# Flamingo layer kernel: rotation tables dropped, keys rotated first, low halves regrouped

### Which function is being tuned?

```python
def xattn(q, k, v, q_norm_w, k_norm_w, w_out):
    q = rms_norm(q, q_norm_w); k = rms_norm(k, k_norm_w)      # split in heads of 32
    q = q * cos + rotate_half(q) * sin
    k = k * cos + rotate_half(k) * sin
    attn = softmax(where(causal, q @ k.T / sqrt(32), -1e30))
    return (attn @ v) @ w_out.T

def ffn(x, A, B, W, bias):
    vecs = einsum('arh,bsh->bsar', A, x)
    _, idx = top_k(norm(vecs), 4)
    routes = one_hot(idx).sum(-2) / 4
    v = einsum('bsa,bsar->bsr', routes, vecs)
    return x @ W.T + bias + einsum('bsa,ajr,bsr->bsj', routes, B, v)

x = x + tanh(g_xattn) * xattn(layernorm(x), ctx, ctx, ...)
x = x + tanh(g_ffn) * ffn(layernorm(x), A, B, W, bias)
```

### Which lines change?

- `tables` goes, with the tables `q_cos`, `q_sin`, `k_cos`, `k_sin`. The norm weight is now multiplied in with the mean's subtraction, and the row's scale in with the sine and the cosine, by instructions with a scalar and a second tensor. This holds for every batch.
- In the opening the keys are rotated, transposed and split before the queries. Their halves lie in `k_norm` and `k_rope`.
- In the step of batch 0 the keys of batch 1 are rotated first, and the low halves of its keys and queries are taken between the quotients of batch 0.
- Each weight matrix has its own room and is loaded by one DMA ("o" and "a" first, "w" and "b" after the first queries' stacking); the low half lies where the matrix arrived. VectorE splits the pieces of "o" and GpSimd all ten others.
- Norm weights, cosines and constants are loaded from ScalarE's queue, and half of the first queries are stacked from there.

```diff
-        stage = [x_out[...], spread[...], ..., x_res[...]]
+        for k, s in w_shape.items():
+            at = (nc.sbuf_base + 31) // 32 * 32
+            w_in[k] = sb(f"w_{k}_in", s)
+            w_lo[k] = nc.alloc_sbuf_tensor_at(f"w_{k}_lo", [P, *s], F32R, offset=at)
...
 def rotate_queries(n, t, part, after, behind=None):
-    dve.tensor_scalar(normed, x_next[:, t, :], aggr[:, t, 0:1], rms[:, 0, t:t + 1],
-                      ALU.subtract, ALU.mult)
+    dve.scalar_tensor_tensor(out=normed, in0=x_next[:, t, :], scalar=aggr[:, t, 0:1], in1=qw_b[:, :],
+                             op0=ALU.subtract, op1=ALU.mult)
     for s in range(2):
-        dve.tensor_tensor(halves(product, s), halves(normed, 1 - s), halves(q_sin[:, t, :], s), ALU.mult)
+        dve.scalar_tensor_tensor(out=halves(product, s), in0=halves(normed, 1 - s), scalar=scale,
+                                 in1=turn, op0=ALU.mult, op1=ALU.mult)
...
-    dve.tensor_tensor(out, heads(normed), heads(q_cos[:, t, :]), ALU.mult)
-    dve.tensor_tensor(out, out, heads(product), ALU.add)
+    dve.scalar_tensor_tensor(out=each, in0=each, scalar=scale, in1=turn, op0=ALU.mult, op1=ALU.mult)
+    dve.tensor_tensor(out, heads(normed), heads(product), ALU.add)
...
 # VectorE, opening
-    tables(dve, "q_tables", HEADS, qw_b, q_cos, q_sin)
+    rotate_keys(n, None)
+    rotate_queries(n, 0, 0, False, "k_roped")
+    rotate_queries(n, 0, 1, False)
+    low_keys(n)
+    rotate_queries(n, 1, 0, False)
+    rotate_queries(n, 1, 1, False)
+    low_queries(n, 0)
+    low_queries(n, 1)
+    ...
+    for c in range(2):
+        split_lo(dve, c)
...
 # VectorE, step of batch 0
+    maxima_of(i, range(0, HEADS))
+    row_statistics(n)
+    statistics(n)
+    ...
+    rotate_keys(n, None)
+    rotate_queries(n, 0, 0, True, "k_roped")
+    ...
+    inverse_sums(i, 0)
+    quotient(i, 0)
+    low_keys(n)
+    quotient_lo(i, 0)
+    inverse_sums(i, 1)
+    quotient(i, 1)
+    low_queries(n, 0)
+    quotient_lo(i, 1)
+    low_queries(n, 1)
+    residual(i, None)
...
 # GpSimd, opening
     root(0)
-    tables(pool, "k_tables", KV, kw_b, k_cos, k_sin)
-    split_lo(pool, 0)
-    split_lo(pool, 1)
     for g in range(KV):
         stack_keys(pool, g, f"first_keys{g}")
-    split_lo(pool, 4)
+    for c in range(2, 6):
+        split_lo(pool, c)
     root(1)
...
 # GpSimd, step of batch 0: after the selects
-    for c in range(len(stage), len(W_PIECES)):
+    for c in range(6, 9):
         split_lo(pool, c)
...
+    root(n + 1)
+    for c in range(9, len(W_PIECES)):
+        split_lo(pool, c)
```

More of the change, by code:

```diff
@@ L159, in build @@
         q_hi, q_lo = vecs[:, 0:CHUNKS, :], vecs[:, CHUNKS:ROUTES, :]
-        k_hi, k_lo = roped[:, 0, 0:SEQ], roped[:, 0, SEQ:2 * SEQ]
+        k_hi, k_lo = (k[:, :, :].rearrange("p t c -> p (t c)") for k in (k_norm, k_rope))
         spread = sb("spread", [ROUTES, SEQ], BF16)
@@ L170, in build @@
         v_lo = sb("v_lo", [SEQ], F32R)
[L173 to L181, removed]
         banks = [ctx.enter_context(nc.psum_tensor(f"bank{k}", [P, 512], F32)) for k in range(BANKS)]
@@ L206, in build, with due @@
         ONCE = ("const_loaded", "trig_loaded", "expand_loaded", "vectors_loaded", "gates_loaded", "w_hi_done",
-                "w_lo_by_pool", "w_lo_by_dve", *(f"w{s}_loaded" for s in range(len(stage))), "q_tables", "k_tables", "gated", "constants", "expand_ready", "fills", *(f"first_keys{g}" for g in range(KV)), "exponents")
+                *(f"w_{k}_split" for k in "oawb"), *(f"w_{k}_loaded" for k in "oawb"), "gated", "constants", "expand_ready", "fills", *(f"first_keys{g}" for g in range(KV)), "exponents")
         S = {k: sem(k) for k in (*PER, *ONCE)}
-        def wait(eng, name, batch, done=None):
-            eng.wait_ge(S[name], PER[name] * batch + (PER[name] if done is None else done))
+        def due(name, batch, done=None):
+            return PER[name] * batch + (PER[name] if done is None else done)
         def settled_wait(eng, name, batch, done=None):
@@ L232, in stack_keys, with in_pieces, load_weights, pieces @@
                               ks[g * HD:(g + 1) * HD]).then_inc(S[name], 16)
[L234 to L238, removed]
+        def in_pieces(w):
+            return w[:, :, :].rearrange("p a b -> p (a b)").rearrange("p (c e) -> p c e", e=PIECE)
+        def load_weights(eng, name):
+            eng.dma_start(in_pieces(w_in[name]), pieces(name)).then_inc(S[f"w_{name}_loaded"], 16)
+        def pieces(name):
+            cs = [c for c, (of, _) in enumerate(W_PIECES) if of == name]
+            return a["weights"][cs[0]:cs[-1] + 1].rearrange("c p e -> p c e")
         def split_lo(eng, c):
-            s = c % len(stage)
             eng.wait_ge(S["w_hi_done"], c + 1)
[L244 to L262, removed]
+            eng.tensor_tensor(w_part(w_lo, c), w_part(w_in, c), w_part(w_hi, c).bitcast(F32), ALU.subtract
+                              ).then_inc(S[f"w_{W_PIECES[c][0]}_split"], 1)
         READ = {"yT": lambda n: ("yT_lo_ready", n + 1), "scores": lambda n: ("maxed", 2 * n + 2),
@@ L293, in settle @@
             def settle():
-                wait(eng, name, batch, count[0])
+                eng.wait_ge(S[name], due(name, batch, count[0]))
             return did, settle
         def halves(ap, s):
-            return ap.rearrange("p (g n s d) -> p g n s d", g=KV, s=2, d=HD // 2)[:, :, :, s, :]
+            return ap.rearrange("p (h s d) -> p h s d", s=2, d=HD // 2)[:, :, s, :]
         def run(eng, step):
@@ L309, in run @@
             step(BATCHES, "F", "FA")
[L311 to L324, removed]
         block = ctx.enter_context(nc.Block())
@@ L363, in step @@
                                  ).then_inc(S["expand_loaded"], 16)
+                    sp.wait_ge(S["q_step"], due("q_step", 0, 5))
+                    load_rows(1)
+                    sp.wait_ge(S["k_step"], due("k_step", 0, 2))
+                    load_ctx(1)
+                    sp.wait_ge(S["k_lo_ready"], due("k_lo_ready", 0))
+                    sp.wait_ge(S["q_lo_ready"], due("q_lo_ready", 0))
+                    for g in (0, 2):
+                        stack_queries(sp, g)
+                    load_values(0)
+                    load_res(0)
+                    return
                 if "A" in here:
                     if "A" in before:
[L366 to L370, removed]
+                        sp.wait_ge(S["pv_done"], due("pv_done", i - 1))
                     if here != "ANX":
+                        load_values(i)
+                        sp.wait_ge(S["biased"], due("biased", i - 1))
+                        sp.wait_ge(S["y_ready"], due("y_ready", i - 1))
                         load_res(i)
                     if "X" in here and "F" in here:
-                        wait(sp, "q_step", i + 1, 5)
+                        sp.wait_ge(S["q_step"], due("q_step", i + 1, 5))
                         load_rows(i + 2)
-                    wait(sp, "minus_ready", i)
+                    sp.wait_ge(S["minus_ready"], due("minus_ready", i))
                     for t in range(TILES):
@@ L419, in take @@
                         if name != implied:
-                            wait(pe, name, i + AHEAD[stage_] - ago, count)
+                            pe.wait_ge(S[name], due(name, i + AHEAD[stage_] - ago, count))
                     return bank(kind, n)
@@ L645, in step @@
                     attend(1)
-                    for u in range(3):
+                    for u in (2, 0, 1):
                         qk_transposed(u)
                 elif N and not F:
-                    for u in range(3):
+                    for u in (2, 0, 1):
                         qk_transposed(u)
@@ new lines, in high_queries @@
+                def high_queries(t):
+                    act.wait_ge(S["qkT_done"], due("qkT_done", n, t + 1 if "F" in here else t + 2))
+                    if t == 0 and "F" in here:
+                        act.wait_ge(S["vsum_ready"], due("vsum_ready", f))
+                    nc.scalar.copy(q_hi[:, :, t * P:(t + 1) * P].bitcast(F32R),
+                                   bank("qkT", t)[:, :].rearrange("p (c q) -> p c q", c=CHUNKS)
+                                   ).then_inc(S["q_hi_ready"], 1)
@@ new lines, in high_y @@
+                def high_y(t):
+                    act.wait_ge(S["yT_done"], due("yT_done", i, t + 1))
+                    nc.scalar.copy(yT_hi[:, :, t * P:(t + 1) * P],
+                                   bank("yT", t)[:, :].rearrange("p (c q) -> p c q", c=CHUNKS)
+                                   ).then_inc(S["yT_hi_ready"], 1)
+                if here == "NX":
+                    act.dma_start(qw_b[:, :], a["qw"].broadcast_to([P, DIM])).then_inc(S["vectors_loaded"], 16)
+                    act.dma_start(trig[:, :, :].rearrange("p a t d -> p (a t d)"),
+                                  a["const"][:, CONST_COLS["cos"][0]:CONST_COLS["sin"][1]]
+                                  ).then_inc(S["trig_loaded"], 16)
```

(110 more changed lines are left out.)

273 lines of the change are left out of this document (118 added, 155 removed).

### What does the profiler show before the change?

The page is one execution under the profiler, slowest core; times in us unless marked ns, Lnnn a source line. Parts: engine busy times, 40 slices in busy tenths (PEclk is TensorE's granted clock), DMA queues, the critical chain, the costliest instruction groups (busy, mean ns, idle before and its releaser), DMA issues.

```text
span 483.9 us, 8517 instructions
## 1 busy us (share of the span) xinstructions
PE 435.1 (90%) x2678; PEld 329.0 (68%) x2678; DVE 390.4 (81%) x1137; ACT 151.5 (31%) x287; POOL 124.1 (26%) x128
## 2 busy tenths in 40 slices
PE   0146778999999999999999999999999999999997
PEld 0134248857896579748886689757984888558875
DVE  5979988989897989888997989798978883686062
ACT  0452521371026301360136202540237013610320
POOL 3473653040313122031214031212213111402100
PEclk9999898999999999999999999999999999999999
DMA  6775263200531044301530054103510153001001
GB/s 211 312 159 198 96 154 93 71 10 15 134 112 56 0 96 121 99 0 43 148 113 12 0 126 134 56 0 80 139 45 1 41 121 102 1 2 39 5 1 43
DMA packets 23445, 38.59 MB, mean 80 GB/s; under 512 B 4672, under 2 KB 11968, under 8 KB 23424
## 3 DMA queue, kind: packets, MB, share of 16 engines
q1 hardware_dynamic: 21888, 33.74, 25.3%
q10 hardware_dynamic: 1152, 4.19, 2.3%
q0 software_dynamic: 384, 0.39, 0.4%
HBM read 18.25 MB, written 4.19 MB: 46 GB/s over the span
## 4 chain that ended last, share of the span: by engine, by line
PE 37%; issue 23%; DVE 22%; ACT 7%; POOL 3%; SPq 3%; DMA 2%; DVEq 0%; PEldq 0%; PEld 0%; ACTq 0%; POOLq 0%
PE bank L426 15%; PE acc L426 14%; ACT probs L707 5%; PE bank L452 4%; POOL r_rms L1156 2%; PE bank L477 2%; DVE probs L879 2%; SPq L231 2%; DVE vecs L910 2%; ACT spread L755 1%; SPq L226 1%; DMA vecs<-in_kw 1%; DVE u_lo L957 1%; POOL probs L1147 1%; DMA k_stack<-roped 1%
## 5 line engine op out<-in xcount | busy, mean ns | idle before, releaser
L879 DVE CUSTOM_DVE_ANT_0 probs<-bank,const 128x128 f32<-128x128 f32 (+1 forms) x256 | 73.3, 351 | 8.9 <-PE bank L452 8.1
L1147 POOL TENSOR_SCALAR_AFFINE_SELECT probs<-probs 128x512 f32<-128x512 f32 x64 | 46.1, 755 | 93.8 <-ACT probs L707 93.7
L707 ACT ACTIVATE probs<-bank 128x512 f32<-128x512 f32 x96 | 49.1, 634 | 24.8 <-PE bank L513 24.8
L1156 POOL TENSOR_TENSOR r_rms<-r_rms,minus_half 128x1 f32<-128x1 f32 x16 | 21.5, 1346 | 128.6 <-DVE r_rms L993 128.6
L731 ACT ACTIVATE probs<-bank 128x512 f32<-128x512 f32 x32 | 19.1, 598 | 95.2 <-PE bank L426 95.2
L452 PE MATMUL bank<-k_stack,q_stack 96*128 96x256 f32 x256 | 41.5, 308 | 7.5 <-PEq L448 6.5
L452 PEld LDWEIGHTS bank<-k_stack,q_stack 96*128 96x128 f32 x256 | 37.2, 210 | 10.2 <-PEq L448 7.5
L426 PE MATMUL bank<-yT_hi,w_a_hi 128*128 128x256 f32 x256 | 41.7, 286 | 1.1 <-DVE maxima L879 1.1
L426 PE MATMUL bank<-yT_hi,w_a_lo 128*128 128x256 f32 x256 | 41.0, 282 | 0.0
L426 PE MATMUL bank<-yT_lo,w_a_hi 128*128 128x256 f32 x256 | 40.6, 281 | 0.0
L793 ACT CAST yT_hi<-bank 128x512 fp32r<-128x512 f32 x16 | 9.4, 588 | 97.9 <-PE bank L437 97.9
(11 more groups left out here) (129 smaller groups left out, 827.1 us busy)
## 6 DMA issues: line engine op xcount, KB each, us to landing
q_stack<-vecs SPq DMA_DIRECT2D x96, 128.0 KB, 2.3
x_next<-in_x SPq DMA_DIRECT2D x8, 512.0 KB, 3.5
x_res<-in_x SPq DMA_DIRECT2D x8, 512.0 KB, 3.4
out<-x_out SPq DMA_DIRECT2D x16, 256.0 KB, 2.1
k_stack<-roped SPq DMA_DIRECT2D x84, 32.0 KB, 1.9
probs<-in_weights ACTq DMA_DIRECT2D x3, 512.0 KB, 8.7
ctx_next<-in_ctx SPq DMA_DIRECT2D x8, 128.0 KB, 2.1
in_yT<-in_weights ACTq DMA_DIRECT2D x2, 512.0 KB, 6.9
```

What stands on the lines that cost most here:

```text
L707: nc.scalar.activation(to, bank("st", u)[:, :], ACT.Exp).then_inc(S["exp_done"], 1)
L879: dve.tensor_tensor_reduce(slot, ps[:, k * SEQ:k * SEQ + keys], mask[:, 2 * P - keys:2 * P], 1.0, LOWEST, ALU.add, ALU.max, maxima[:, t * ...
L1147: pool.affine_select(out=block_, in_=block_, compare_op=ALU.is_ge, fill=0.0, base=0, pattern=[[0, GROUP], [1, P]], channel_multiplier=-1). ...
L1156: pool.tensor_tensor(r_rms[:, t:t + 1], r_rms[:, t:t + 1], minus_half[:, 0:1], ALU.pow).then_inc(S["y_rooted"], 1)
```

### How fast was the old version?

| what | value |
|---|---|
| median of 3 runs | 485.95 us |
| profiled execution | 485.69 us, span 483.9 us |
| TensorE matmul busy | 435.1 us (90%) |
| VectorE busy | 390.4 us (81%) |
| ScalarE busy | 151.5 us (31%) |
| GpSimd busy | 124.1 us (26%) |

### What was expected?

TensorE was taken as the bound from batch 1 on, with a chain through VectorE, GpSimd and the stacking before it. 486 us, minus 13 gained in opening and batch 0, plus 1 lost later, gave 474 us, range 467 to 481.

### What happened to the run time?

The kernel now needs 0.71% more time.

The changed kernel takes 488.42 us (median of 12 runs, 487.26 to 493.14) against 486.07 us before (12 runs, 484.21 to 486.58): the ratio is 1.0071, with a 95% interval of 1.0042 to 1.010. It is slower by 0.7%, where 474 us were forecast. The profiled execution is the longest of the twelve, 493.14 us with a span of 491.4 us; the profiled span before was 483.9 us. So a trace here shows an execution 4.7 us longer than the median, and its parts need not add up to the difference of the medians.

The account below looks back on a forecast made before the run.

Parts of the forecast that it names:

- 13 us gained in the opening and the step of batch 0: Up to the transposes of y of batch 0: these were to come at 61 to 62 us instead of 74.4.
- 1 us lost in all later contention and rotation: From batch 1 on: later weight splits contending and wider rotation were together to add 1 us to the total.
- What bounds the kernel: Whole kernel: TensorE bounds it from batch 1 on; before, it waits for a chain through VectorE, GpSimd and the stacking.
- Scores from 33.0 to about 22 us, 10.5 earlier: Opening: with keys rotated from 8.1 us, first scores were to start at 22 to 22.5 us instead of 32.99.
- The second root held by GpSimd's splits of "a" to 33 us, 1 to 2 us lost: Batch 0: four GpSimd splits of 2.4 us precede the second root, so rotation starts near 33 us, 1 to 2 late.
- Sums at 44 to 45 us, y transposed at 61 to 62: Batch 0: first sums at 44 to 45 us, transposes of y at 61 to 62 instead of 74.4.
- Later splits hidden beside batch 1, 1 us in contention: Batch 1: the later weight splits were to run hidden beside it, costing perhaps 1 us in contention.
- Loop, 0 to 1 us, rotation 0.4 us more a batch: Loop: rotation costs VectorE some 0.4 us more a batch, but TensorE is the bound: 0 to 1 us for all.
- The way to the other side, 488 us: Late weights; splits hold second root and selects some 14 us; loop pays 2 to 3; about 488 us; chance of slower 0.05.

### Why was the prediction wrong?

The forecast was 474 us, 12 us faster; measured are 488.42, 2.4 us slower. The sum was 13 us gained in the opening and the step of batch 0, and 1 us lost in all later contention and rotation. Both terms failed, the first by more.

Of the 13 us that the front (everything up to the y transposes of batch 0) was to gain, the traced execution shows 0.8. Even with the late weight splits left out the kernel took 483.5 us, 9.5 above the forecast.

That the change made the kernel slower, and not a little faster, has one main cause: the late low halves of the weights on GpSimd. The kernel before took all four pieces of "b" in the waits of the front (53.9 to 67.8 us); the changed one takes three of them behind it. These subtractions of 2.4 to 2.8 us fall on the rotation between the first maxima of batch 1. VectorE's two sine products read two operands from SBUF and wait for one subtraction each: 4.97 us where 0.88 are needed. The maxima behind them come late, TensorE stands 3.0 us, and its clock is at the lower level for 6.8 us. The step of batch 1 took 59.0 us instead of 52.7. With only these three subtractions left out it took 53.8 us and the kernel 483.5 us, 4.9 less, 0.5% under the kernel before (which does that work).

Point by point:

- *What bounds the kernel: TensorE from batch 1 on, a chain through VectorE before it.* Right.
- *Scores from 33.0 to about 22 us, 10.5 earlier.* This is the step that failed first. The 32.99 us were read from the chain of waits, but the chain enters TensorE at the second group of keys: TensorE's timeline of the kernel before has its first scores at 30.50 us. After, they came at 28.8, so 1.7 us were gained. Of the 6.4 us between 22.4 and 28.8, 1.5 are the first root (8.63 instead of 7.08 us: VectorE waits 1.6 us longer for x); 3.4 are stacking and landing, 7.9 us from the last low half of the queries to the first score instead of 4.5; the remaining 1.5 are rotation and low halves. The last maxima of batch 0 ended 2.1 us earlier than before (38.7 against 40.8). With the 2 MB load of "a" moved behind the stacks the scores came only 1.6 us sooner; the four groups' stacks, issued on two queues side by side, are the likely rest, which was not tried.
- *The second root held by GpSimd's splits of "a" to 33 us, 1 to 2 us lost.* It was not held by them. The maxima ended at 38.7 us and the statistics after them at 41.2; the splits were done at 39.8. The root came at 41.3 us, and at 41.1 with no split on GpSimd. It is a cliff, though: with "a" loaded later the root came at 49.7 us and the kernel took 502.5 us.
- *Sums at 44 to 45 us, y transposed at 61 to 62.* Measured 57.05 and 74.0. Of the 12.5 us, 6.4 are the late scores and some 3 more the way from there to the rotation of batch 1, which was to start near 33 us and started at 42.35. From there to the sums the forecast has 11 to 12 us. It took 14.7, beside the selects and two weight splits, and 10.8 with no low half on GpSimd: the rotation was sized right, and the contention with the weight splits was left out. From the sums to y 17 us were forecast and 17 measured. With no low half on GpSimd the sums came at 53.0, y at 67.7 and the kernel took 481.3 us. The 2.2 us behind the sums in this difference are the lower clock that follows TensorE's wait of 5.07 us for the rotation.
- *Later splits hidden beside batch 1, 1 us in contention.* This step turned a small gain into a loss: 5.2 us of the step of batch 1 in the traces, 4.9 us in the medians. GpSimd's idle time was read as free. What its instructions hold on VectorE, and VectorE on TensorE, wasn't followed, although the forecast itself names the key norm that stood 4.61 us beside such splits.
- *Loop, 0 to 1 us, rotation 0.4 us more a batch.* Mis-sized: 1.9 us. VectorE pays 0.8 us a batch for the wider forms, and the loop's steps grow by 0.3 us each, that of batch 6 by 1.2, while the last is 0.6 shorter. With the old forms of rotation put back (no scalar in the products, norm weights left out) the steps after batch 1 took 315.2 us, as before the change.
- *Moving the three splits to VectorE* was no way out: 487.8 us. Just ahead of the maxima of batch 1 they are in the way on VectorE too, and beside the rotation on GpSimd. A later place on GpSimd was not tried.
- *The way to the other side, 488 us: weights landing late, splits holding the second root by 14 us, 2 to 3 us in the loop.* The number came out, the way did not: no weights were waited for, the root was not held, and only the loop's 1.9 us are as it says.

### What carries over to other kernels?

Work given to an idle GpSimd is not free: before it is placed, ask what VectorE runs beside it. Here VectorE instructions with both operands in SBUF each waited for up to a whole GpSimd subtraction, and those that read one operand from PSUM did not. A bad place for it is the stretch where VectorE empties the banks of the engine that bounds the kernel, and VectorE's own extra work was nearly as bad there.

A start time in the chain of waits is where the chain passes, not where the stage begins. Read the first instruction of the stage from the engine's timeline before subtracting.

When a chain gets shorter in the front, check that what used to run in its waits still has a wait to run in: here 24 us of weight halves on GpSimd had to be placed again.

### What did the runs show of the hardware?

- An instruction with a scalar and two tensors cost VectorE more than the product of the two tensors without the scalar (482 against 422 ns), and more than one with a tensor and two scalars (745 against 540 ns). From a view of the lines that write the rotation's scratch tile, 133 to 440 us, before and after (count, then minimum, median and maximum in ns):

```profile
L843 DVE TENSOR_TENSOR scratch<-scratch,q_sin x20: 417/422/427, 133.7 to 355.8; 128x256 f32<-128x256 f32 x20
...
L839 DVE TENSOR_SCALAR scratch<-x_next,aggr,rms x10: 535/540/543, 133.1 to 354.9; 128x512 f32<-128x512 f32 x10
```

```profile
L843 DVE SCALAR_TENSOR_TENSOR scratch<-scratch,rms,trig x20: 478/482/485, 139.5 to 364.4; 128x256 f32<-128x256 f32 x20
...
L834 DVE SCALAR_TENSOR_TENSOR scratch<-x_next,aggr,qw_b x10: 741/745/749, 138.7 to 363.2; 128x512 f32<-128x512 f32 x10
```

- A pause of 1.76 us on TensorE (three splits on VectorE) came with as long a stretch at the lower clock, from 78.8 to 85.6 us, as a pause of 3.01 us (the changed kernel), from 86.9 to 93.7: a short wait of the bound engine can cost more than itself. The length of a pause alone does not tell: with the old forms of rotation TensorE stood 3.41 us in the step of batch 0 and the clock stayed at its upper level behind it, while behind a wait of 3.14 us, with the old forms and without the three late splits, it was at the lower one.
- Two instruction streams that held each other up took turns, one instruction each. A pair of VectorE instructions of 0.88 us thus took 4.97 us beside GpSimd subtractions of 2.4 to 2.8 us.
